# Four passes of an output projection computed during the last unit of attention

## The chip, the cores and the metric

The kernel runs on one core of one Trainium2 chip. The metric is the device time of one execution in microseconds. The kernel before took 1555.26 us, the median of three runs (1554.69 to 1557.81).

## The reference

The program is one transformer layer with normalisation behind each half: attention with relative position biases and a causal mask, then a layer of 48 experts, each of which picks its own tokens. The shapes are two sequences of 2048 tokens, 256 features and 16 heads of 16.

```python
# scores = q @ k / 4 + rel_bias[h, i - j], masked where j > i
attn = softmax(scores);  out = (attn @ v).reshape(b, t, d)
x = layernorm(x + out @ WO.T + bO)
logits = x @ Wr.T                              # 4096 tokens, 48 experts
vals, idx = top_k(logits.T, 128);  w = softmax(vals)
h = gelu(einsum('ecd,esdm->ecsm', x[idx], W1) + b1)
y = (einsum('ecsm,esmk->ecsk', h, W2) + b2).reshape(E, 128, 256) * w
x = layernorm(x + scatter_add(idx, y))
```

The change concerns the third of these lines, `x = layernorm(x + out @ WO.T + bO)`, and the order of the work around it.

## The kernel before

The program is written out engine by engine, with semaphores for every dependence, so the order on each engine is the order of the code. It has these stages: projections to queries, keys and values; attention in eight groups of four heads; the output projection with the first normalisation and the router's logits, in eight passes; the search for each expert's 128 largest logits on DVE; the experts; the last normalisation.

**Attention.** A group has 40 steps, in units of one block of 512 queries each: block 0 has 4 steps, block 1 has 8, block 2 has 12 and block 3 has 16, so block 3 is steps 24 to 39. A step takes 128 keys: PE computes four heads' scores into banks 0 to 3 (`scores`, L1412), adds the position bias by small matmuls where the keys lie near the queries (`add_bias`, L1423), ACT takes the exponentials of two heads at a time (L775), and PE sums the values of the step before (`values`, L1463) into bank 6. PE also computes each row's maximum half a group ahead, over a ring of three banks (`RING`, banks 4, 5 and 7), which DVE reads; for the last group this has ended by step 20, so in steps 20 to 39 of group 7 DVE and the ring are used for a block's end only. At a block's end DVE copies the sums (`take_output`), PE turns them (`turn_output`, L1480), DVE divides and writes the rows (`normalise`, L980), and SP stores them to `attended` in device memory.

**The eight passes.** Pass `i` covers 512 tokens: of each sequence `u` (0 and 1) the rows 128i to 128i + 127 and 1024 + 128i onwards, so passes 0 to 3 need query blocks 0 and 2 only, passes 4 to 7 blocks 1 and 3. For each `u`, SP loads the attended rows (`at_in`) and x (`xr`), 256 KB each; POOL adds the output bias to x (`xb`); PE turns the attended rows (`attended`, L1564), ACT copies them (`atT`), PE multiplies by WO (`project_out`, L1573), and DVE adds (`res`), takes mean and variance, and scales (`norm1`, L1052). The square root between them is ACT's (`root`). The scaled rows `x1` are stored by SP, turned by PE (`turn_x1`, L1583), copied by ACT (`x1T`) and multiplied by the router's weights (`route`, L1592); ACT keeps the logits. There is one buffer of `res` and `x1` for each `u`. PE runs pass `i`'s projection, then the transposes of pass i − 1's x1, the transposes of pass i + 1's attended rows and the router of pass i − 1. The first load waits until all attended rows are stored, and the search (L1100) waits for all logits. The expert weights that don't fit beside attention are loaded when the last x1 is stored.

A matmul of 32-bit operands appears in the trace as two instructions of each kind, so a pass's eight matmuls with WO are 16 there.

## Time and profile before

| stretch, us from the span's start | PE busy | ACT busy | DVE busy | granted clock |
|---|---|---|---|---|
| 1093.7 to 1111.3, end of attention and first pass | 9.33 of 17.60 | 1.83 | 3.16 | 0.71 |
| 1111.3 to 1161.3, the passes after it | 47.03 of 50.00 | 20.67 | 38.90 | 0.99 |
| 1161.3 to 1247.1, first search | 3.08 of 85.80 | 2.79 | 77.05 | 0.50 |
| 1247.1 to 1558.3, experts and last normalisation | 264.81 of 311.20 | 130.04 | 185.30 | 0.93 |

The profiled execution took 1560.67 us, of which 1558.3 are the span that the trace covers. A busy time is the sum of an engine's instructions in a stretch; the granted clock is TensorE's, 1.00 being 2.4 GHz and 0.50 being 1.2 GHz. The chain of work that ended last is followed back from the last instruction to what released each step; an engine can be busy in a stretch and not be on it. PE's matmuls are pipelined and their ends are modelled, so that starts say more than lengths.

### The profile page before, as it was taken

To read this page: it belongs to the slowest core of one execution; us is meant where nothing else is said; L and a number is where in the kernel's file an instruction comes from. 1 tells how busy PE (TensorE), PEld (TensorE's weight loads), DVE (VectorE), ACT (ScalarE), POOL (GpSimd) and SP (SyncE) were. 2 spreads that over 40 slices of the span, in tenths; PEclk is the share of its full clock that TensorE was granted. 3 is DMA by queue.
4 is the path that set the end of the run, shared out by engine and by line. 5 is a ranking of instruction groups with operands and counts; after the bars stand their busy time and mean duration, and the time that the engine had idled before them with its cause. 6 is when DMAs were issued, how large, how long until landed. Compare 5 with 4: busy or idle time off the path is not lost.

```text
span 1558.3 us, 31279 instructions
## 1 busy us (share of the span) xinstructions
PE 1363.0 (87%) x12240; PEld 663.4 (43%) x12240; DVE 1106.8 (71%) x3414; ACT 743.0 (48%) x1207; POOL 243.9 (16%) x296
## 2 busy tenths in 40 slices
PE   6898999999999999999999999999770099999980
PEld 4554333333333323333333333322660099999970
DVE  4478777777777777787778877860479878863336
ACT  2433555555555556466456456457330034444434
POOL 3322100000000000000000000000320134445434
PEclk9999999999999999999999999999885599999995
DMA  5876523122143112212212200000569268988858
GB/s 167 249 245 226 160 80 73 38 75 67 57 152 73 56 59 67 66 59 66 66 59 61 72 5 6 9 4 5 179 229 369 76 183 239 251 236 240 249 141 323
DMA packets 157043, 196.35 MB, mean 126 GB/s; under 512 B 29408, under 2 KB 117376, under 8 KB 155808
## 3 DMA queue, kind: packets, MB, share of 16 engines
q1 hardware_dynamic: 147680, 181.76, 37.9%
q0 software_dynamic: 9216, 12.59, 4.0%
q8 instruction: 97, 1.59, 0.4%
q14 instruction: 50, 0.41, 0.1%
HBM read 149.75 MB, written 48.75 MB: 127 GB/s over the span
## 4 chain that ended last, share of the span: by engine, by line
PE 74%; DVE 12%; ACT 6%; DMA 3%; issue 2%; SPq 1%; POOL 1%; ACTq 0%; DVEq 0%; POOLq 0%
PE banks L1471 15%; PE banks L1460 14%; PE banks L1418 14%; PE banks L1675 12%; PE banks L1432 5%; ACT probs L775 5%; PE banks L1690 3%; DVE dump L957 3%; PE banks L1392 2%; PE banks L1579 2%; DVE mpart L961 2%; DVE top_i L1102 1%; DVE top_v L1100 1%; DVE logits L1104 1%; PE banks L1483 1%
## 5 line engine op out<-in xcount | busy, mean ns | idle before, releaser
L775 ACT ACTIVATE probs<-banks 128x1024 f32<-128x1024 f32 (+3 forms) x640 | 538.2, 893 | 413.4 <-PE banks L1432 319.2
L957 DVE CUSTOM_DVE_ANT_0 dump<-banks,bq 128x512 f32<-128x512 f32 (+3 forms) x896 | 520.6, 630 | 144.3 <-PE banks L1460 142.3
L1460 PE MATMUL banks<-K,Q 96*128 96x512 bf16 (+3 forms) x1280 | 435.6, 351 | 17.8 <-DVE mpart L957 5.9
L1418 PE MATMUL banks<-Q,K 99*128 99x512 bf16 (+3 forms) x1280 | 402.2, 349 | 14.6 <-ACT probs L775 11.5
L1471 PE MATMUL banks<-probs,Vs 128*32 128x512 f32 (+3 forms) x2560 | 300.0, 541 | 0.2 <-ACT probs L775 0.2
L1460 PEld LDWEIGHTS banks<-K,Q 96*128 96x128 bf16 x1280 | 123.8, 97 | 320.0 <-DVE mpart L957 149.8
L961 DVE TENSOR_REDUCE mpart<-banks 128x1 f32<-128x512 f32 (+3 forms) x384 | 189.4, 551 | 53.3 <-PE banks L1460 52.8
L1675 PE MATMUL banks<-xgT,w 128*128 128x128 f32 x1536 | 195.9, 287 | 1.2 <-DVE xgT L1263 1.2
L1418 PEld LDWEIGHTS banks<-Q,K 99*128 99x128 bf16 x1280 | 121.4, 98 | 176.4 <-ACT probs L775 106.6
L1675 PEld LDWEIGHTS banks<-xgT,w 128*128 128x128 f32 x1536 | 186.8, 198 | 9.6 <-issue 9.6
L837 ACT ACTIVATE hid<-banks,b_c 128x128 f32<-128x128 f32 x384 | 109.4, 368 | 152.0 <-PE banks L1675 152.0
L633 POOL CAST m_parts<-negm 128x16 bf16<-128x16 f32 x32 | 6.3, 196 | 865.2 <-DVE negm L967 865.2
L1432 PE MATMUL banks<-bk,flip 64*32 64x512 f16 (+3 forms) x3584 | 104.2, 301 | 0.0
L1471 PEld LDWEIGHTS banks<-probs,Vs 128*32 128x32 f32 x2560 | 50.4, 108 | 92.3 <-issue 86.2
L1263 DVE COPY xgT<-banks 128x256 f32<-128x256 f32 x48 | 20.3, 423 | 87.9 <-PE banks L1663 87.9
L957 DVE DVE_READ_ACCUMULATOR2_ANT mpart<- 128x1 f32 x896 | 74.3, 83 | 0.0
L1392 PE MATMUL banks<-xT,WT 128*128 128x512 f32 x128 | 64.6, 636 | 0.9 <-ACT xT L740 0.7
L1432 PEld LDWEIGHTS banks<-bk,flip 64*32 64x32 f16 x3584 | 31.0, 88 | 67.2 <-issue 64.4
L1625 PE MATMUL banks<-ident,top_v 128*128 128x128 f32 x2 | 0.7, 374 | 63.1 <-DVE rev L1117 63.1
L745 ACT ACTIVATE parts<-banks,bqk_s 128x512 bf16<-128x512 f32 x32 | 22.0, 687 | 65.0 <-PE banks L1392 37.7
L1690 PE MATMUL banks<-hid,w 128*64 128x128 f32 x768 | 52.5, 279 | 0.0
L647 POOL TENSOR_TENSOR parts<-rest,parts 128x512 bf16<-128x512 f32 x32 | 36.7, 1158 | 94.6 <-ACT parts L750 94.6
(165 smaller groups left out, 1087.2 us busy)
## 6 DMA issues: line engine op xcount, KB each, us to landing
w<-L_ffn_W SPq DMA_DIRECT2D x48, 1024.0 KB, 6.0
bq<-bias_wide SPq DMA_DIRECT2D x8, 2048.0 KB, 8.5
w<-L_ffn_W SPq DMA_DIRECT2D x48, 256.0 KB, 9.4
v_groups<-v_st SPq DMA_DIRECT2D x8, 1024.0 KB, 7.7
Vs<-v_groups SPq DMA_DIRECT2D x8, 1024.0 KB, 4.9
q_split<-parts SPq DMA_DIRECT2D x48, 128.0 KB
k_split<-parts SPq DMA_DIRECT2D x48, 128.0 KB
Q<-q_split SPq DMA_DIRECT2D x32, 192.0 KB, 3.0
```

The lines of the kernel that those rows point to most:

```text
L647: nc.gpsimd.tensor_tensor(parts[:, j, 2], rest[:, j % 2], parts[:, j, 1], ALU.subtract).then_inc(s["s3_done"], 1)
L775: nc.scalar.activation(probs[:, kt % 2, half, :, q0:QB], ps[:, 2 * half:2 * half + 2, q0:QB], ACT.Exp).then_inc(s["exp_done"], 1)
L837: nc.scalar.activation(hid[:, n % 2, j, :], ps[:, 2 + 2 * (n % 2) + j // 4, (j % 4) * P:(j % 4 + 1) * P], ACT.Gelu, bias=b1_c[:, n, j:j + ...
L957: V.tensor_tensor_reduce(out=dump[:, place, 0:width], in0=bank[:, 0:width], in1=bq_of[p][:, h, col:col + width][:, ::-1], scale=1.0, scala ...
L961: V.reduce_max(dst, bank[:, 0:width], AX.X).then_inc(s["max_done"], 1)
L1392: last = mm(ps[:, 2 + j % 2, :], lhsT=WT[:, j // 2, it, (j % 2) * P:(j % 2 + 1) * P], rhs=xT[:, n % 2, it, :], start=it == 0, stop=it == D ...
L1418: last = mm(ps[:, h, q0:QB], lhsT=Ks[p][0:ROWS + MROWS, h, kt * P:(kt + 1) * P], rhs=Qs[p][0:ROWS + MROWS, h, qb * QB + q0:(qb + 1) * QB], ...
L1432: last = mm(ps[k0:k0 + 32, h, q0:q0 + band], lhsT=flip[64 * (h % 2):64 * (h % 2) + 64, :], rhs=bk_of[p][64 * (h % 2):64 * (h % 2) + 64, h ...
L1460: mm(ring_bank(g, (t, h))[:, 0:(hi - lo) * P], lhsT=Qs[p][0:ROWS, h, i * P:(i + 1) * P], rhs=Ks[p][0:ROWS, h, lo * P:hi * P], start=True, ...
L1471: last = mm(ps[32 * h:32 * h + 32, 6, q0:QB], lhsT=Vs_of[p][:, kt, h, :], rhs=probs[:, kt % 2, h // 2, h % 2, q0:QB], start=kt == 0, stop= ...
L1675: last = mm(ps[:, 2 + 2 * (n % 2) + m // 4, (m % 4) * P:(m % 4 + 1) * P], lhsT=w1_of[w][:, sl, it, :].rearrange("p (c j) -> p c j", j=2)[: ...
L1690: last = mm(ps[64 * side:64 * side + 64, 1, h * P:(h + 1) * P], lhsT=w2_of[w][:, sl, j * KO:(j + 1) * KO], rhs=hid[:, n % 2, 2 * sl + j, : ...
```

## The change

The first four passes (`EARLY`) are split into halves, one for each `u`. Steps 28 to 36 of the last group each end with a call of `early_pe` on PE: the transposes of half `k` and the projection of half `k - 1`, into the three ring banks. On DVE `early_dve` copies the transposes (ACT did that), adds the half before and takes its mean and variance. `res` and the statistics get four buffers, `x1` too. The variances of the four passes go through one square root and one reciprocal, and behind attention DVE scales the four passes in a row (`scale_rows`), while PE turns and routes them. SP loads the tokens of these passes once blocks 0 and 2 are stored, so ahead of the store of the last block, and the tokens of pass 4 behind the first two stores of x1. Passes 4 to 7 run as before. The new tiles lie where other tiles of a later stage are, and no other work changes its place.

```diff
+EARLY, EARLY_STEP = 4, 28
...
-        at_in = sc("at_in", [P, 2, 2, D], F32)
...
+        x1 = sc("x1", [P, EARLY, 2, 2, D], F32)
+        x1T = sc("x1T", [P, 2, 2, DT, PAIR], F32)
...
+        with ExitStack() as ls:
+            sl = sb_in(ls)
...
+            res = sl("res", [P, EARLY, 2, 2, D], F32)
...
-            store_att(7, 3, 1, 3)
-            for u in range(2):
-                sp.wait_ge(att_stored[u], 16 * 16)
...
+            sp.wait_ge(att_stored[0], 16 * 16)
             for u in range(2):
                 load_tokens(0, u)
-            next_tokens(1)
-            for i in range(0, PAIRS - 2):
+            for i in range(1, EARLY):
+                next_tokens(i)
+            store_att(7, 3, 1, 3)
+            for u in range(2):
+                store_x1(0, u)
+            sp.wait_ge(att_stored[1], 16 * 16)
+            next_tokens(EARLY)
+            for i in range(1, EARLY):
+                for u in range(2):
+                    store_x1(i, u)
+            next_tokens(EARLY + 1)
+            for i in range(EARLY, PAIRS - 2):
...
+            act.wait_ge(s["var_done"], 1)
+            nc.scalar.activation(std[:, :, :], var[:, :, :], ACT.Sqrt).then_inc(s["std_done"], 1)
+            turn_x1(0)
+            for i in range(1, EARLY):
+                turn_x1(i)
+                keep_logits(i - 1)
+            keep_logits(EARLY - 1)
+            turn_attended(EARLY)
+            turn_attended(EARLY + 1)
+            root(EARLY)
...
+            def sum_half(i, u, bank):
+
+                dve.wait_ge(s["y_ready"], 2 * i + u + 1)
+                dve.wait_ge(s["xb_done"], 2 * i + u + 1)
+                V.tensor_tensor(res[:, i % EARLY, u], bank.rearrange("p (v n) -> p v n", v=2), xb[:, u], ALU.add
+                                ).then_inc(s["res_done"], 1)
+
+            def mean_half(i, u):
+                dve.wait_ge(s["res_done"], 2 * i + u + 1)
+                for v in range(2):
+                    V.bn_stats(stats[:, i % EARLY, 2 * u + v], res[:, i % EARLY, u, v]).then_inc(s["ln_stats"], 1)
+                dve.wait_ge(s["ln_stats"], 4 * i + 2 * u + 2)
+                for v in range(2):
+                    V.bn_aggr(mv[:, i % EARLY, 2 * u + v], stats[:, i % EARLY, 2 * u + v]).then_inc(s["ln_aggr"], 1)
+
+            def early_dve(k):
+                if k < 2 * EARLY:
+                    dve.wait_ge(s["at_turned"], k + 1)
+                    V.tensor_copy(atT[:, k % 2].rearrange("p t c -> p (t c)"), ps[:, RING[k % 2], :]
+                                  ).then_inc(s["at_copied"], 1)
+                if k > 0:
+                    sum_half((k - 1) // 2, (k - 1) % 2, ps[:, RING[2], :])
+                    mean_half((k - 1) // 2, (k - 1) % 2)
+
...
+                    if g == GROUPS - 1 and EARLY_STEP <= t <= EARLY_STEP + 2 * EARLY:
+                        early_dve(t - EARLY_STEP)
...
+            dve.wait_ge(s["ln_aggr"], 4 * EARLY)
+            V.tensor_scalar(var[:, :, :], mv[:, :, :, 1], EPS, None, ALU.add).then_inc(s["var_done"], 1)
...
+            def scale_rows(i):
+                j = i % EARLY
+                for u in range(2):
+                    if i >= EARLY:
+                        dve.wait_ge(x1_stored[u], 16 * (i - EARLY + 1))
+                        dve.wait_ge(s["x1_turned"], 2 * (i - EARLY) + u + 1)
+                    for v in range(2):
+                        last = V.tensor_scalar(x1[:, j, u, v], res[:, j, u, v], mv[:, j, 2 * u + v, 0:1],
+                                               rstd[:, j, 2 * u + v:2 * u + v + 1], ALU.subtract, ALU.mult)
+                    last.then_inc(s["x1_done"], 1)
+
...
+            dve.wait_ge(s["std_done"], 1)
+            V.reciprocal(rstd[:, :, :], std[:, :, :]).then_inc(s["ln_rstd"], 1)
+            dve.wait_ge(s["ln_rstd"], 1)
+            for i in range(EARLY):
+                scale_rows(i)
+            for i in range(EARLY, PAIRS):
...
+            def turn_attended(i, u, bank):
+                pe.wait_ge(at_loaded[u], 16 * i + 16)
+                for it in range(DT):
+                    for v in range(2):
+                        last = tp(bank[:, it * PAIR + v * P:it * PAIR + (v + 1) * P],
+                                  at_in[:, u, v, it * P:(it + 1) * P], ident[:, :])
+                last.then_inc(s["at_turned"], 1)
+
+            def project_half(i, u, bank):
+                pe.wait_ge(s["at_copied"], 2 * i + u + 1)
+                for v in range(2):
+                    for it in range(DT):
+                        last = mm(bank[:, v * D:(v + 1) * D], lhsT=atT[:, u, it, v * P:(v + 1) * P],
+                                  rhs=WOT[:, it, :], start=it == 0, stop=it == DT - 1)
+                last.then_inc(s["y_ready"], 1)
+
+            def early_pe(k):
+
+                if k < 2 * EARLY:
+                    if k == 0:
+                        pe.wait_ge(s["att_done"], NQB * GROUPS - 1)
+                        pe.wait_ge(s["m_copied"], NQB * GROUPS)
+                    wait(pe, s["at_copied"], k - 1)
+                    turn_attended(k // 2, k % 2, ps[:, RING[k % 2], :])
+                if k > 0:
+                    wait(pe, s["res_done"], k - 1)
+                    project_half((k - 1) // 2, (k - 1) % 2, ps[:, RING[2], :])
 
...
+                    if g == GROUPS - 1 and EARLY_STEP <= t <= EARLY_STEP + 2 * EARLY:
+                        early_pe(t - EARLY_STEP)
...
-            pe.wait_ge(s["att_done"], NQB * GROUPS - 1)
+            pe.wait_ge(s["res_done"], 2 * EARLY)
...
+                first = 2 if i in (1, 3) else 4
...
-            attended(0)
-            project_out(0)
-            attended(1)
-            for i in range(1, PAIRS - 1):
+            turn_x1(0)
+            for i in range(1, EARLY):
+                turn_x1(i)
+                route(i - 1)
+            route(EARLY - 1)
+            attended(EARLY)
+            project_out(EARLY)
+            attended(EARLY + 1)
+            for i in range(EARLY + 1, PAIRS - 1):
```

PE in the last unit of attention. The first piece is before, step 36 and the start of step 37; banks are the eight PSUM banks, Q and K the operands of the scores, bk the biases, Vs the values.

```order
L1418 MATMUL banks<-Q,K 128x512 x4
L1432 MATMUL banks<-bk,flip 32x512 x16
L1471 MATMUL banks<-probs,Vs 32x512 x4
L1418 MATMUL banks<-Q,K 128x384 x4
L1432 MATMUL banks<-bk,flip 32x384 x16
```

The same place now, from the end of step 35 on, where at_in are attended rows and WOT is WO transposed.

```order
L1533 MATMUL banks<-ident,at_in 128x128 x4
L1541 MATMUL banks<-WOT,atT 128x256 x4
L1461 MATMUL banks<-Q,K 128x512 x4
L1475 MATMUL banks<-bk,flip 32x512 x16
L1514 MATMUL banks<-probs,Vs 32x512 x4
L1541 MATMUL banks<-WOT,atT 128x256 x4
L1461 MATMUL banks<-Q,K 128x384 x4
L1475 MATMUL banks<-bk,flip 32x384 x16
```

Between a step's sums of values and the next step's scores there now stand four transposes and four matmuls of the projection; in step 28 only the transposes, in step 36 only the projection.

PE behind attention, before: the turn of the last block's sums, and then the passes from the first on.

```order
L1483 MATMUL banks<-ident,o_sb 128x128 x4
L1569 MATMUL banks<-ident,at_in 128x128 x8
L1579 MATMUL banks<-WOT,atT 128x256 x8
L1569 MATMUL banks<-ident,at_in 128x128 x8
L1579 MATMUL banks<-WOT,atT 128x256 x8
L1588 MATMUL banks<-ident,x 128x128 x8
```

The same place now, where x are the scaled rows and WrT the router's weights.

```order
L1526 MATMUL banks<-ident,o_sb 128x128 x4
L1652 MATMUL banks<-ident,x 128x128 x16
L1663 MATMUL banks<-x1T,WrT 32x128 x16
L1652 MATMUL banks<-ident,x 128x128 x8
L1663 MATMUL banks<-x1T,WrT 32x128 x16
L1652 MATMUL banks<-ident,x 128x128 x8
L1663 MATMUL banks<-x1T,WrT 32x128 x32
L1533 MATMUL banks<-ident,at_in 128x128 x8
L1541 MATMUL banks<-WOT,atT 128x256 x8
```

The transposes and router matmuls of passes 0 to 3 stand together behind attention, and the first projection there is that of pass 4.

## Rows read from the trace of the kernel before

**Rows 1.** Busy time by stretch: length, PE, PEld, DVE, ACT, POOL, clock, DMA, GB/s.

```profile
1055.50:1093.70 38.20, 35.13 (x333) 8.04 (x332) 1.37 (x3) 28.46 (x33) 0.00 (x0) 1.00 0.02 4
```

**Rows 2.** Chain that ended last: start us, us, what; the unit's steps.

```profile
1064.89 1.95 ACT probs L775 x2
...
1078.77 0.60 PE banks L1418 x2
1079.38 0.34 PE banks L1432 x8
1079.73 1.95 ACT probs L775 x2
```

**Rows 3.** Timeline (start us, us, engine, line, operation): scores of that unit, PE.

```profile
1062.04 1.27 PE L1418 MATMUL banks<-Q,K 99*128 99x512 bf16 x4
...
1064.24 1.04 PE L1418 MATMUL banks<-Q,K 99*128 99x512 bf16 x4
...
1066.21 1.27 PE L1418 MATMUL banks<-Q,K 99*128 99x512 bf16 x4
...
1077.86 0.60 PE L1418 MATMUL banks<-Q,K 99*128 99x512 bf16 x2
...
1078.77 0.60 PE L1418 MATMUL banks<-Q,K 99*128 99x512 bf16 x2 [0.31 <-ACT probs L775]
...
1080.81 0.60 PE L1418 MATMUL banks<-Q,K 99*128 99x512 bf16 x2
```

**Rows 4.** Timeline, DVE: rows of queries 1024 to 1535, copy of the last sums.

```profile
1059.55 0.42 DVE L989 TENSOR_TENSOR att<-banks,recip 128x256 f32<-128x256 f32 x1
...
1093.75 0.69 DVE L978 COPY o_sb<-banks 128x512 f32<-128x512 f32 x1 [33.78 <-PE banks L1471]
```

**Rows 5.** Chain that ended last, from the end of attention on.

```profile
1096.07 1.94 DMA attended<-att
...
1099.01 4.40 DMA at_in<-attended
...
1104.57 5.60 PE banks L1579 x16
...
1110.64 0.59 ACT atT L792
1111.28 3.72 PE banks L1579 x16
```

**Rows 6.** Chain that ended last, one pass, and the search's first instruction.

```profile
1137.11 3.65 PE banks L1579 x16
1140.76 0.87 PE banks L1588 x8
1141.63 0.87 PE banks L1569 x8
1142.50 1.01 PE banks L1600 x32
...
1161.33 1.24 DVE top_v L1100
```

**Rows 7.** Busy time by stretch, two us each, columns as in rows 1.

```profile
1097.00:1099.00 2.00, 0.00 (x0) 0.00 (x0) 0.00 (x0) 0.00 (x0) 0.00 (x0) 0.89 0.25 64
...
1107.00:1109.00 2.00, 2.00 (x7) 1.61 (x6) 0.69 (x1) 0.00 (x0) 0.21 (x1) 0.55 0.72 211
...
1156.00:1158.00 2.00, 0.75 (x16) 0.42 (x4) 1.66 (x7) 0.53 (x3) 0.00 (x0) 1.00 0.00 0
...
1160.00:1162.00 2.00, 0.98 (x23) 0.53 (x12) 0.67 (x1) 1.21 (x3) 0.00 (x0) 0.50 0.89 295
```

**Rows 8.** Timeline: transposes at half and full clock, scaling of a pass.

```profile
1103.45 1.12 PE L1569 MATMUL banks<-ident,at_in 128*128 128x128 f32 x4 [1.38 <-DMA at_in<-attended]
...
1135.06 1.04 PE L1569 MATMUL banks<-ident,at_in 128*128 128x128 f32 x8
...
1137.49 1.38 DVE L1078 TENSOR_SCALAR x<-res,mv,rstd 128x256 f32<-128x256 f32 x4
```

More of the change, by code:

```diff
@@ L1069, in norm1 @@
-                dve.wait_ge(s["std_done"], i + 1)
-                V.reciprocal(rstd[:, :], std[:, :]).then_inc(s["ln_rstd"], 1)
-                dve.wait_ge(s["ln_rstd"], i + 1)
-                for u in range(2):
-                    if not (isinstance(i, int) and i == 0):
-                        dve.wait_ge(x1_stored[u], 16 * i)
-                        dve.wait_ge(s["x1_turned"], 2 * i + u - 1)
-                    for v in range(2):
-                        last = V.tensor_scalar(x1[:, u, v], res[:, u, v], mv[:, 2 * u + v, 0:1],
-                                               rstd[:, 2 * u + v:2 * u + v + 1], ALU.subtract, ALU.mult)
-                    last.then_inc(s["x1_done"], 1)
@@ L1082, in _ @@
-            norm1(0)
-            for i in range(1, PAIRS):
+                    mean_half(i, u)
+                dve.wait_ge(s["ln_aggr"], 4 * i + 4)
+                V.tensor_scalar(var[:, j], mv[:, j, :, 1], EPS, None, ALU.add).then_inc(s["var_done"], 1)
+                dve.wait_ge(s["std_done"], i - EARLY + 2)
+                V.reciprocal(rstd[:, j], std[:, j]).then_inc(s["ln_rstd"], 1)
+                dve.wait_ge(s["ln_rstd"], i - EARLY + 2)
+                scale_rows(i)
+            dve.wait_ge(s["std_done"], 1)
@@ L1594, in route @@
                 pe.wait_ge(s["x1_copied"], 2 * i + 2)
[L1595 to L1596 removed]
+                wait(pe, s["lg_copied"], 2 * i)
                 for x in range(2):
```

74 lines of the change are left out of this document (25 added, 49 removed).

## The prediction

> **What bounds the kernel now.** I read the engines' busy times by stretch first, then the chain of work that ended last, then the timeline where the chain changes hands, and last the granted clock in short stretches.
>
> By stretch, the last unit of attention (queries 1536 to 2047 of the last group, steps 24 to 39, 1055.5 to 1093.7 us) keeps PE at 35.1 of 38.2 us, ACT at 28.5 and DVE at 1.4 [rows 1]. PE's figure includes pipelined overlap, so the chain has to say who holds it. Outside the band of biases PE's scores start at 1062.04, 1064.24 and 1066.21: two steps in 4.17 us, in which ACT has its 2 × 1.95 of exponentials to do, and one step of 1.97 that PE fills by itself with no wait, so both engines are nearly full [rows 2, 3]. In a step with bias the chain is scores 0.60, bias 0.34, exponentials 1.95; PE's step is 1080.81 − 1077.86 = 2.95 long, and in it PE stands still: two score matmuls start at 1077.86 and the next two only at 1078.77, though two more take 1.04 − 0.60 = 0.44 [rows 2, 3]. DVE does nothing for 33.78 us before it copies the last sums [rows 4].
>
> After attention come eight passes of the output projection. Between the last attended rows (their store is issued at 1096.07) and the projection of the second pass (1111.28) lie 15.2 us, in which the chain is a store (1.94), token loads (4.40), transposes, and the first projection, 5.60 us at half clock [rows 5]. From there a pass is PE's alone: projection 3.65, two sets of transposes 0.87 each, router 1.01, in all 6.40 us, until DVE starts the search for the largest logits at 1161.33 [rows 6].
>
> **The change part by part.** One pass is two halves; a half is 4 transposes and 4 matmuls with WOT.
>
> Into attention. Eight halves go into steps 28 to 36. By the steady pass a half costs PE (3.65 + 0.87) / 2 = 2.26 us [rows 6]; eight are 18.1. They stand at the end of a step, where ACT has its exponentials to do, so PE's own waits for ACT are covered first: 0.23 in steps 29 to 31 (2.20 against 1.97 [rows 3]), and in the six steps 32 to 37 some 0.47 each, as in the band step shown (0.91 from the first pair to the second, less 0.44), together 2.8. So 18.1 − 3.0 = 15.1 us more. Steps become 1.97 + 2.26 = 4.2 us long without bias and about 4.7 with it, and PE alone sets them. Bounds: 13.6 if each of nine steps gives back 0.5, 18.1 if none gives anything back.
>
> Beside it, at no cost: DVE copies the transposes (0.69 for that shape [rows 4]), sums, and takes the statistics, one half in 4.2 us, where its share of a whole pass now fits into 6.40 [rows 6]. PE projects a half one step after it was turned, so a copy has a whole step. POOL's add of x and the output bias and the loads have two steps, 8.4 us, where a pair of loads took 4.40 [rows 5]. If one of these slips, PE stands by the slip, as the projection is ahead of the next scores in its queue, and ACT behind them. The first load is the tight one: the rows it needs are written at 1059.55 + 0.42 = 1059.97 [rows 4], stored 1.94 later, and at the end of attention both halves were there 5.4 us after the store landed (1103.41 − 1098.01 [rows 5]), which is 1067.4; the second half is wanted near 1068.7, the first near 1066.3. The first is issued first; were it as late as the second, PE would stand 1.1 us once. I take 0.
>
> Out of the passes. Four passes of 6.40 us leave the stretch between 1111.28 and 1161.33: −25.6 us. Their transposes of x1 and router matmuls are still to do, between the end of attention and the projection of the sixth pass, which takes the place of the second.
>
> The gap between. It was 15.2 us. DVE's reciprocal and the first scaling (a pass takes 1.38 [rows 8], a half 0.69) give PE its first x1 about 1.2 us after the attended rows; the square root waits for nothing on that path, since the variances are ready before the last copy. The four passes cost PE 4 × (0.87 + 1.01) = 7.5 at full clock and 0.7 of waiting for the first copies, so 9.4; the transposes of the fifth pass, 0.44 for a half, ACT's copy 0.59 and a hand-over of 0.2, its projection 3.65 and the transposes of the sixth, 0.87, make 15.2. At full clock this part therefore neither gains nor loses, and the loads of the fifth pass, issued behind the first two stores of x1, have some 7 us.
>
> The clock is the open term. Before, PE's last weighted sums ended at 1093.7 (DVE copies them from 1093.75 [rows 4]), only four transposes followed, and the granted clock fell from 2.4 to 1.2 GHz near 1098.6 (0.89 of the stretch 1097 to 1099 [rows 7]), 4.9 us later. It came back at 1108.8 (0.55 of the stretch to 1109), when the first projection had run 4.2 us of its 5.60 [rows 5, 7]. It fell again at 1160, after the last projection had ended and while PE had only transposes and router matmuls with gaps [rows 7]. In the changed kernel PE's last weighted sums end 2.3 us ahead of the attended rows, and transposes alone follow for 6 us. I take it that the clock falls 2.6 us after the attended rows and stays low through the transposes and router, until the projection of the fifth pass has run for some 4 us. At half clock four transposes last 1.12 where eight last 1.04 [rows 8], the double; a projection 5.60 against 3.65 [rows 5, 6]; the router is not shown there, its bounds are 1.01 and 2.02, and I take the double, as for the transposes, its nearest row. By 2.6 us the first 0.9 of the 7.5 is done, 6.6 remain and last 13.2, to 15.8; half the transposes 0.9, copy and hand-over 0.8, to 17.5; projection 5.6, to 23.1; transposes, 0.87 with the clock back, to 24.0. Against 15.2 this is +8.8 us, between 0 (full clock) and what the second rival gives.
>
> Matmuls that follow each other without a long wait for a DMA keep the clock, says the Trainium skill, "TensorE: Matmul & The Clock Gate", section "Loop structure matters more than you think". By that rule the changed kernel, which has no wait for a load behind attention, would stay at 2.4 GHz and the sum would be −10.5; the trace agrees with it at 1096 and not at 1160, where no load was waited for and the clock fell.
>
> Everything behind the search keeps its order and moves with it; its weights were and are loaded after the last store of x1.
>
> Sum: +15.1 − 25.6 + 8.8 = −1.7 us. The profiled execution took 1560.67 (span 1558.3), 5.4 above the median of 1555.26; the terms are differences inside it, so the forecast is 1555.26 − 1.7, about 1553.5, and 1559.0 for an execution like the profiled one.
>
> **The rivals.** First, the clock holds, or is back at once: 15.1 − 25.6 + 0 = −10.5, 1544.8. For it: at 1156 to 1158 PE was busy 0.75 of 2 us and the clock was still 1.00 [rows 7], and no load is waited for any more. Against it: two falls in this trace, both with transposes at their end.
>
> Second, and slower: the half clock outlasts the projection of the fifth pass. Before, it took 4.2 of 5.6 us to come back, so a little more is enough. A pass at half clock costs 1.95 more in the projection, 1.74 in its transposes, 1.0 in the router, 4.7 in all. One such pass gives −1.7 + 4.7 = +3.0, 1558.3; two give 1563. From 0.4 of a pass on, the kernel is slower than before. Against it: the projections are the one work in which the clock did come back [rows 5, 7].
>
> Third, a half is dearer inside attention than in a pass: nothing given back (18.1), and the first load late (1.1): −1.7 + 3.0 + 1.1 = +2.4, 1557.7. For it: the rows of a half come from a stretch in which nothing of other shapes stands between. Against it: PE's waits in the band steps are plain, and a half has no wait of its own there.
>
> **How the numbers follow.** Forecast 0.65, full clock 0.17, longer half clock 0.11, dearer halves 0.07. What a measurement of this kernel can tell from no change is 0.2%, 3.1 us. The forecast's own error is some 3 us (1.5 on the halves, 2 on when the clock falls and returns, 1 on the router), so 1550.5 to 1556.5; it is faster by over 3.1 in a third of its weight, and within in nearly all the rest. With the first rival wholly faster: 0.22 + 0.17, about 0.40 faster; slower 0.02 from the forecast, 0.08 and 0.04 from the others, 0.14; the same 0.46. The range runs from 1546, a little above the full clock, to 1558.5, one pass at half clock.
>
> **What would show it.** Right: score matmuls of steps 29 to 36 start 4.2 to 4.8 us apart, with ACT waiting for PE; attended rows written 15 us later than before, near 1111; the granted clock falls within 5 us of that and returns in the first projection behind it; four sets of x1 transposes and router matmuls ahead of three steady passes of 6.4 us; the search starts 1 to 3 us earlier. Wrong: a granted clock of 1.00 throughout behind attention (first rival), projections of two passes at 5.6 us (second), PE waiting for at_in or atT in steps 28 to 36, or halves of over 2.5 us (third).

## The result, and the profile after

The changed kernel takes 1546.4 us, the median of four runs (1543.9 to 1547.4), where the kernel before took 1556.3 beside it: a ratio of 0.9934 with a 95% interval of 0.9912 to 0.9957, or 9.9 us less (6.7 to 13.7). The forecast was 1.7 us less, under the 3.1 us that it took for the least that can be told from no change. Timed again with the experiments it came to 0.9938 (0.9924 to 0.9951).

The profiled execution took 1546.3 us, with a span of 1543.9. The two profiles are set side by side between four points that both have: the attended rows of the second last unit (DVE, ahead of the change), the attended rows of the last unit, the first steady projection (second pass before, sixth pass after), and the start of the search. DVE's last instruction for such rows takes 0.42 us: the second row of the table runs from start to start of it, the third from its end. (PE is TensorE, DVE VectorE, ACT ScalarE, POOL GpSimd and SP SyncE.)

| stretch | before, us | after, us | difference | forecast |
|---|---|---|---|---|
| start to the attended rows of the second last unit | 1059.55 | 1057.30 | −2.2 | 0 |
| from there to those of the last unit | 36.06 | 50.50 | +14.4 | +15.1 |
| their end to the first steady projection | 15.25 | 17.87 | +2.6 | +8.8 |
| that projection to the search | 50.05 | 24.86 | −25.2 | −25.6 |
| search to the end of the span | 397.0 | 393.0 | −4.0 | 0 |

Two of these points after, the attended rows of the last unit and the search's first instruction, in DVE's timeline:

```profile
1107.80 0.42 DVE L1005 TENSOR_TENSOR att<-banks,recip 128x256 f32<-128x256 f32 x1
...
1150.95 1.23 DVE L1143 MAX8 top_v<-logits 128x8 f32<-128x1024 f32 x1 [3.68 <-ACT logits L815]
```

The first row of the table holds nothing of the change; in twelve other profiles of either order it lies between 1054.5 and 1063.3. The other four make −12.2 us.

**Attention.** The chain of waits of the changed kernel in the middle of the last unit (start, length, engine and line; L1461 scores, L1514 values, L1533 the transposes of a half, L1541 its projection):

```profile
1071.24 1.73 PE banks L1541 x8
1072.97 0.87 PE banks L1461 x4
1073.84 1.00 PE banks L1514 x8
1074.83 0.59 PE banks L1533 x4
1075.42 1.73 PE banks L1541 x8
```

Where ACT's exponentials and PE took turns in the chain before [rows 2], PE now follows PE. A step without bias is 1075.42 − 1071.24 = 4.18 us long, and the halves cost 0.59 + 1.73 = 2.32 each. No wait for a load or a copy stands in this chain.

**The gap.** PE behind attention, in the timeline (start, length, line, operation, tiles; in brackets the idle time before it and what ended it):

```profile
1106.77 0.63 PE L1526 MATMUL banks<-ident,o_sb 128*128 128x128 f32 x4 [0.91 <-DVE o_sb L994]
1109.30 3.10 PE L1652 MATMUL banks<-ident,x 128*128 128x128 f32 x16 [1.90 <-DVE x L1103]
1112.33 1.89 PE L1663 MATMUL banks<-x1T,WrT 128*32 128x128 f32 x32
...
1115.17 1.08 PE L1663 MATMUL banks<-x1T,WrT 128*32 128x128 f32 x32
...
1121.19 3.69 PE L1541 MATMUL banks<-WOT,atT 128*128 128x256 f32 x16 [0.33 <-ACT atT L800]
...
1126.09 3.69 PE L1541 MATMUL banks<-WOT,atT 128*128 128x256 f32 x16
```

The attended rows are done at 1108.22. The first router set lasts 1.89 us, the next ones 1.08: the clock is low in the first and full afterwards. The same by stretches of 2 us (length, then busy time and instructions of PE, PE's weight loads, DVE, ACT and POOL, then the granted clock, DMA share and GB/s):

```profile
1108.00:1110.00 2.00, 0.70 (x5) 0.57 (x6) 1.96 (x7) 0.04 (x1) 0.00 (x0) 1.00 0.28 68
1110.00:1112.00 2.00, 2.00 (x12) 1.77 (x11) 2.00 (x8) 1.55 (x3) 0.00 (x0) 0.65 0.87 273
1112.00:1114.00 2.00, 2.00 (x34) 1.38 (x32) 1.67 (x6) 1.02 (x3) 0.00 (x0) 0.50 0.91 305
1114.00:1116.00 2.00, 2.00 (x48) 1.67 (x40) 0.00 (x0) 1.43 (x4) 1.28 (x1) 0.99 0.86 271
```

0.65 means that 0.6 of the first 2 us were still at 2.4 GHz: the clock fell at 1110.6, 2.4 us behind the attended rows, and rose at 1114.0. In between PE had x1 transposes and router matmuls; the first projection starts 7 us after the rise.

**The end.** In the kernel before two of DVE's small instructions in the last normalisation took 2.3 us instead of 0.16; in the changed kernel none did. The experiments on it show the rows.

### The profile page after: what moved, and what is told of

The parts are those of the page before. It is cut to its first block, busy times and chain, and to the rows that moved or that the text cites. A ratio compares the mean times of both kernels' runs of the same rounds, so it can differ in the third digit from the quotient of the medians.

```text
span 1543.9 us, 31271 instructions
## 1 busy us (share of the span) xinstructions
PE 1358.1 (88%) x12240; PEld 661.2 (43%) x12240; DVE 1106.5 (72%) x3416; ACT 739.6 (48%) x1196; POOL 243.9 (16%) x296
## 4 chain that ended last, share of the span: by engine, by line
PE 74%; DVE 14%; ACT 5%; DMA 3%; issue 2%; SPq 1%; POOL 1%; ACTq 0%; DVEq 0%; POOLq 0%
PE banks L1514 16%; PE banks L1503 14%; PE banks L1461 14%; PE banks L1743 12%; PE banks L1475 5%; ACT probs L783 4%; DVE dump L973 4%; PE banks L1758 3%; DVE mpart L977 2%; PE banks L1435 2%; PE banks L1541 2%; DVE top_i L1145 1%; DVE top_v L1143 1%; DVE logits L1147 1%; PE banks L1526 1%
## 5 line engine op out<-in xcount | busy, mean ns | idle before, releaser
L1461 PE MATMUL banks<-Q,K 99*128 99x512 bf16 (+3 forms) x1280 | 401.0, 349 | 12.7 <-ACT probs L783 9.8
L1514 PE MATMUL banks<-probs,Vs 128*32 128x512 f32 (+3 forms) x2560 | 300.0, 541 | 0.2 <-ACT probs L783 0.2
L1461 PEld LDWEIGHTS banks<-Q,K 99*128 99x128 bf16 x1280 | 122.9, 98 | 166.2 <-ACT probs L783 93.0
L1514 PEld LDWEIGHTS banks<-probs,Vs 128*32 128x32 f32 x2560 | 50.4, 108 | 92.3 <-issue 86.2
```

Of the source, the lines that this page charges most:

```text
L1461: last = mm(ps[:, h, q0:QB], lhsT=Ks[p][0:ROWS + MROWS, h, kt * P:(kt + 1) * P], rhs=Qs[p][0:ROWS + MROWS, h, qb * QB + q0:(qb + 1) * QB], ...
L1514: last = mm(ps[32 * h:32 * h + 32, 6, q0:QB], lhsT=Vs_of[p][:, kt, h, :], rhs=probs[:, kt % 2, h // 2, h % 2, q0:QB], start=kt == 0, stop= ...
```

## The experiments

All ratios are to the kernel before, timed beside each kernel. "Gap" is the time from the end of the last attended rows to the first steady projection.

**The changed kernel again.** No edit.

> The changed kernel as it stands, timed beside the others so that they can be set against it on one chip. If the first timing was right: 9 to 10 us below the kernel before, 1545 to 1547 us. Both theories below speak of the granted clock behind attention. Theory A: the clock comes back wherever PE runs without gaps, whatever the instructions are, so it is low for a few us behind the attended rows and full again while PE turns and routes the first four passes. Theory B, the one of the prediction: it comes back only in a projection. The profile of this run should show the fall 2 to 3 us behind the attended rows and the return again (A: 3 to 4 us later, ahead of the projection of the fifth pass; B would have it in that projection, near 15 us later).

Measured: 1548.2 us, ratio 0.9938 (0.9924 to 0.9951). The last unit took 50.51 us, the gap 18.66, the passes 25.15, the rest 393.1. The attended rows ended at 1107.45, and the first projection behind them starts at 1121.21:

```profile
1107.00:1108.00 1.00, 0.00 (x0) 0.00 (x0) 0.94 (x4) 0.00 (x0) 0.00 (x0) 0.79 0.00 0
...
1114.00:1115.00 1.00, 1.00 (x12) 1.00 (x8) 0.00 (x0) 0.41 (x2) 0.70 (x1) 0.80 0.81 278
```

So the clock fell near 1107.6, already 0.1 us behind the attended rows, and was back near 1114.4, after 6.8 us, still among transposes and router matmuls and ahead of any projection. A low stretch that was 3.4 us longer made the gap 0.8 longer.

**PE kept busy through the end of attention.**

```diff
             values(7, 1, 3, 15)
+            filler(2)        # matmuls of no use with WOT, into bank 0
             pe.wait_ge(s["res_done"], 2 * EARLY)
             turn_output(7, 3, ps[:, RING[len(LAST) % 3], :])
+            filler(4)
```

> Six matmuls of no use are added on PE around the last transposes of attention, 2 ahead of turn_output and 4 behind it, 0.43 us each, so that PE does not stand still while DVE copies, divides and scales. Theory A (PE's idle time sets the fall, and PE at half clock sets the gap): the granted clock stays at 1.00 from attention to the end of the passes; the gap from the attended rows to the projection of the fifth pass shrinks from 17.9 to 15.5 to 16.5 us, so 1.5 to 2 us less than the changed kernel, 1544.5. Rival: the gap is set by DVE's scaling and ACT's copies; then the clock holds and the time is that of the changed kernel within 0.5 us, or longer by up to 0.9 where the two matmuls delay turn_output.

Measured: 1546.0 us, ratio 0.9922 (0.9909 to 0.9934), which the interval doesn't part from the changed kernel. By stretches the clock held:

```profile
1114.00:1126.00 12.00, 11.02 (x175) 8.42 (x174) 5.59 (x18) 7.53 (x18) 2.56 (x2) 1.00 0.84 266
1126.00:1140.00 14.00, 11.68 (x91) 9.57 (x91) 8.98 (x30) 4.06 (x11) 5.10 (x4) 1.00 0.71 223
```

Yet the gap is 17.73 us, from 1114.17 to 1131.90, in the profiled execution, which is the slowest of seven (1554.1 us). PE's timeline shows where the gain went:

```profile
1125.75 3.69 PE L1541 MATMUL banks<-WOT,atT 128*128 128x256 f32 x16 [0.33 <-ACT atT L800]
1130.01 0.66 PE L1533 MATMUL banks<-ident,at_in 128*128 128x128 f32 x4 [0.57 <-DMA at_in<-attended]
1131.40 0.66 PE L1533 MATMUL banks<-ident,at_in 128*128 128x128 f32 x4 [0.74 <-DMA at_in<-attended]
1131.90 3.62 PE L1541 MATMUL banks<-WOT,atT 128*128 128x256 f32 x16
```

The projection of the fifth pass starts 11.6 us behind the attended rows instead of 13.0, so the full clock gave 1.4 back. Then PE waits for the rows of the sixth pass, which can be loaded only when those of the fifth are turned, as `at_in` has one buffer for each sequence. With the clock at 2.4 GHz throughout, the gap of this execution is no shorter. The loads of the sixth pass also took longer: issued at 1125.01, right behind six stores of x1 that had kept the DMA engines busy (a share of 1.09 from 1124 to 1125), the first let PE go on 5.0 us later. In the changed kernel they were issued at 1120.46, with a share of 0.22 from 1120 to 1121, and PE did not wait for them 4.3 us later. The passes behind the gap took 26.7 us here (24.9 there). The median of the timing is nevertheless 2.2 us below that of the changed kernel beside it; as the intervals overlap, a gain of this size is neither shown nor excluded. Both expectations hold in a part: the clock held, and something else set the gap; but it was neither DVE's scaling nor ACT's copies.

**Forty-eight transposes of no use** behind the second x1 set:

```diff
                 turn_x1(i)
+                if i == 1:
+                    for _ in range(48):
+                        tp(ps[:, 0, 0:P], ident[:, :], ident[:, :])
                 route(i - 1)
```

> The changed kernel with 48 transposes of no use on PE behind the second set of x1 transposes, ahead of the first router matmuls. Theory A (the half clock ends wherever PE runs without gaps, whatever the instructions are): the granted clock falls near the attended rows as before, and is back at 1.00 within 3.4 to 7 us while PE has transposes alone; the 48 take some 7 us in all, and the search comes 5 to 7 us later than in the changed kernel. Theory B, of the prediction (only a projection brings the clock back): the clock is 0.50 through all 48 transposes, 10.7 us, and through the router matmuls, until the projection of the fifth pass; the search comes 13 us or more later.

Measured, one execution: 1551.4 us; the search starts 47.7 us behind the attended rows, 5.0 more than in the first profile of the changed kernel. PE's stretches and the added group (L1675):

```profile
1112.00:1114.00 2.00, 2.00 (x12) 2.00 (x11) 1.60 (x5) 1.18 (x2) 0.00 (x0) 0.50 0.96 312
1114.00:1116.00 2.00, 2.00 (x18) 2.00 (x17) 0.00 (x0) 0.00 (x0) 1.27 (x1) 0.88 0.92 304
1116.00:1118.00 2.00, 2.00 (x21) 2.00 (x19) 0.00 (x0) 0.00 (x0) 0.00 (x0) 1.00 1.02 354
```
```profile
1112.66 6.30 PE L1675 MATMUL banks<-ident 128*128 128x128 f32 x48
```

The clock rose near 1114.5, while PE had done nothing but transposes since the end of attention. That a projection is needed for it is refuted. The 48 took 6.3 us, where the half clock throughout would have made some 10.4, an estimate from twice the 0.87 us that eight take at full clock [rows 6].

**Turns and router one after the other**, so that PE waits for ACT's copy in each pass:

```diff
-            turn_x1(0)
-            for i in range(1, EARLY):
+            for i in range(EARLY):
                 turn_x1(i)
-                route(i - 1)
-            route(EARLY - 1)
+                route(i)
```

(and the same order for ACT's copies).

> The changed kernel with the first four passes' x1 turned and routed strictly one after the other on PE, so that PE waits for ACT's copies in each pass (some 0.7 us) where it had the next transposes to do. Theory A (gaps on PE keep the clock low): the clock stays at 0.50 beyond 7 us, up to the projection of the fifth pass; the four passes take 14 to 18 us instead of 10 to 11 and the kernel is 4 to 8 us slower than the changed one, 1552 to 1556. Rival (router matmuls alone bring it back, gaps of 0.7 us do not matter): back within 3.4 to 7 us of the fall; only the waits are added, 4 x 0.7, part of them hidden behind the load of the sixth pass: 0.5 to 2.5 us slower than the changed kernel.

Measured: 1549.9 us, ratio 0.9953 (0.9938 to 0.9969); 3 us over the version with the moved tiles (below), timed on the same chip, with intervals that overlap. The gap is 23.9 us. PE and the clock:

```profile
1113.58 1.97 PE L1650 MATMUL banks<-ident,x 128*128 128x128 f32 x8
1116.22 1.93 PE L1661 MATMUL banks<-x1T,WrT 128*32 128x128 f32 x32 [0.68 <-ACT x1T L806]
...
1127.50 3.69 PE L1539 MATMUL banks<-WOT,atT 128*128 128x256 f32 x16 [0.33 <-ACT atT L800]
```
```profile
1111.00:1122.00 11.00, 8.97 (x105) 7.06 (x108) 2.97 (x10) 4.12 (x10) 2.54 (x2) 0.50 0.81 269
...
1124.00:1126.00 2.00, 1.33 (x35) 0.96 (x33) 0.00 (x0) 1.14 (x3) 0.00 (x0) 0.98 0.00 0
```

With a wait of 0.68 us in each pass the clock stayed low for some 13.6 us, and rose near 1124.1, still 3.4 us ahead of a projection. The gap that I had forecast for the changed kernel, 24.0, is what this order gives. The order in which PE takes the next transposes before the router matmuls is worth 6 us of the gap in these profiles: four waits of 0.67 us are 2.7 of it, and the rest goes with the longer low clock. Between the medians it is the 3 us named. The kernel's time rose by less than theory A had said, and by more than its rival.

**A quarter of the work in the halves**: one of four transposes and one of four matmuls, so three quarters of the output projection of passes 0 to 3 are left out.

```diff
-                for it in range(DT):
-                    for v in range(2):
+                for it in range(DT if i >= EARLY else 1):
+                    for v in range(2 if i >= EARLY else 1):
```

(and the same for the matmuls of `project_half`).

> The eight halves inside attention do 1 of their 4 transposes and 1 of their 4 matmuls with WOT; three quarters of the output projection of passes 0 to 3 are left out, all waits, loads, copies and sums stay. Theory A (attention is longer by PE's own work in the halves, less PE's waits): a half falls from 2.26 to some 0.58 us, eight cost 4.6, less the 3 that PE's waits give back, so the attended rows are written only some 2 us later than before instead of 14.4: 12 to 12.5 us less than the changed kernel, about 1534. Rival (part of the 14.4 is waiting for the loads of the tokens, the copies on DVE or the banks): what is left is over 5 us, so less than 9.5 us are saved, and PE is seen waiting for at_in or atT in these steps.

Measured: 1533.5 us, ratio 0.9848 (0.9834 to 0.9862). The last unit takes 37.74 us, 1.7 longer than before, where the full halves make it 14.4 longer. A half's PE instructions in the timeline:

```profile
1065.69 0.33 PE L1533 MATMUL banks<-ident,at_in 128*128 128x128 f32 x1
1065.86 0.60 PE L1542 MATMUL banks<-WOT,atT 128*128 128x256 f32 x2
1066.29 1.03 PE L1461 MATMUL banks<-Q,K 99*128 99x512 bf16 x4
```

By the starts a half is 0.60 us. Eight are 4.8, of which 3.1 are given back by waits of PE that were there before. So attention is longer by PE's own work, and nothing else is seen in it: the loads, DVE's copies and sums and POOL's adds, all still there, are hidden.

**The kernel before with a bridge**: 12 matmuls of no use behind the last transposes.

```diff
             turn_output(7, 3, ps[:, RING[len(LAST) % 3], :])
+            filler(12)
```

> The kernel before, with 12 matmuls of no use on PE behind the last transposes of attention (5.2 us), so that PE has work while the attended rows are stored and the first tokens loaded. It measures what the half clock cost in the gap of the kernel before, whose first projection took 5.60 us against 3.65. Theory A (the clock stays where PE has few gaps): the granted clock stays at 1.00 or falls for less than 5 us; first projection 3.65 to 4.2, gap from the attended rows to the second projection 15.2 becomes 12.5 to 13.5; 1.5 to 2.7 us faster than before. Theory B (the fall came from the missing projection and the 5.2 us end ahead of the loads): clock falls all the same, no change within 1 us. Were it A, the changed kernel's gain over such a kernel would be some 7 to 8 us rather than 10.

Measured: 1557.8 us, ratio 0.9994 (0.9984 to 1.0004). In the profile the clock held and the first projection shrank from 5.60 us [rows 5]:

```profile
1094.00:1102.00 8.00, 5.80 (x30) 4.70 (x29) 0.34 (x1) 0.59 (x1) 1.26 (x1) 1.00 0.49 149
```
```profile
1101.52 0.66 PE L1574 MATMUL banks<-ident,at_in 128*128 128x128 f32 x4 [1.61 <-DMA at_in<-attended]
1102.02 3.62 PE L1584 MATMUL banks<-WOT,atT 128*128 128x256 f32 x16
```

The gap was 12.46 us, where four profiles of the kernel before's order have 13.8 to 15.3. From the attended rows to the search it took 62.9, the others 63.8 to 65.5, so 0.9 to 2.6 less; the timings allow at most 2.5. The step of the mechanism is seen, its worth in the kernel's time is not: it is between nothing and 2.5 us.

**A version that may beat both**: the square root and the scaling of passes 0 to 2 in attention, PE's first x1 transposes ahead of `turn_output`.

```diff
+                    if g == GROUPS - 1 and qb == NQB - 1 and kt == 12:
+                        act.wait_ge(s["var_done"], 1)
+                        nc.scalar.activation(std[:, 0:3], var[:, 0:3], ACT.Sqrt).then_inc(s["std_done"], 1)
...
+            for i in range(3):
+                for u in range(2):
+                    store_x1(i, u)
             store_att(7, 3, 1, 3)
...
+            turn_x1(0)
+            turn_output(7, 3, ps[:, RING[len(LAST) % 3], :])
```

> A version that may beat both: the square root of passes 0 to 2 is taken within the last unit of attention (ACT, at the start of step 36's exponentials), DVE scales these three passes there, x1 lies elsewhere, PE turns the first x1 while DVE copies the last sums, and the first three passes' x1 are stored ahead of the last attended rows. Theory A (the gap behind attention is PE's order and its wait for DVE's scaling, and the clock): PE has work through the end of attention, so the clock stays at 1.00, and the projection of the sixth pass starts 12.5 to 14 us behind the attended rows instead of 17.9; attention is up to 2 us longer, since ACT changes its table twice, 1.28 each; 3 to 5 us less than the changed kernel. Rival (the gap is set by the loads of passes 4 and 5, as the single buffer of at_in allows no earlier ones): the gap stays over 15 us and the kernel is within 2 us of the changed one.

Measured: 1545.0 us, ratio 0.9916 (0.9895 to 0.9937), not parted from the changed kernel. Its profiled execution, the slowest of its six, has a gap of 18.9 us, though the last unit is no longer (50.45) and the router matmuls are done 7 us behind the attended rows. PE then waits 4.33 us for the rows of the fifth pass, and the clock falls 0.2 us after this wait (0.81 from 1123 to 1124), so that the projection takes 5.07 us:

```profile
1123.39 0.94 PE L1547 MATMUL banks<-ident,at_in 128*128 128x128 f32 x4 [4.33 <-DMA at_in<-attended]
1124.11 5.07 PE L1555 MATMUL banks<-WOT,atT 128*128 128x256 f32 x16
```
```profile
1105.99 3.59 SPq L552 DMA_DIRECT2D normed<-x  x6
1111.47 0.36 SPq L462 DMA_DIRECT2D attended<-att  x1
1115.41 0.36 SPq L547 DMA_DIRECT2D at_in<-attended  x1
```

On SP's queue six stores of x1 stand ahead of the store of the attended rows. That store, issued at 1111.47, lets the loads go only at 1115.41, 3.9 us later; before it took 1.94 [rows 5]. This execution is 6.9 us above the median of the six, so the gap of the others may be shorter.

**The same with the stores behind the loads.** SP stores the attended rows, loads the fifth pass, and only then stores x1, one or two passes at a time.

```diff
-            for i in range(3):
-                for u in range(2):
-                    store_x1(i, u)
             store_att(7, 3, 1, 3)
             sp.wait_ge(att_stored[1], 16 * 16)
             next_tokens(EARLY)
-            for u in range(2):
-                store_x1(3, u)
+            for i in range(2):
+                for u in range(2):
+                    store_x1(i, u)
             next_tokens(EARLY + 1)
...
```

> The version with the square root and the scaling of passes 0 to 2 within attention, in which the stores of x1 are issued behind the loads of the tokens of pass 4, two and one pass at a time, where six of them stood ahead of the last attended rows. Theory A (there the store of the attended rows, 3.9 us, and the second load of pass 4, 7 us, stood behind those stores): pass 4's rows are in 7 to 7.5 us behind the attended rows, PE does not wait more than 0.5 us for them, the clock stays at 1.00, and the projection of the sixth pass starts 13 to 14.5 us behind the attended rows (17.9 in the changed kernel, 18.9 with the stores ahead); search some 4 us earlier, and 3 to 5 us less than the changed kernel. Rival (the loads take this long for another reason, or the loads of pass 5, which need pass 4's rows turned, are late next): 15.5 us or more, and less than 2 us gained.

Measured: 1544.6 us, ratio 0.9920 (0.9906 to 0.9933). The clock is 1.00 from attention to the end of the passes, and PE's timeline has:

```profile
1113.61 0.66 PE L1550 MATMUL banks<-ident,at_in 128*128 128x128 f32 x4 [0.66 <-DMA at_in<-attended]
1114.11 3.62 PE L1558 MATMUL banks<-WOT,atT 128*128 128x256 f32 x16
...
1119.74 0.66 PE L1550 MATMUL banks<-ident,at_in 128*128 128x128 f32 x4 [1.49 <-DMA at_in<-attended]
1120.23 3.62 PE L1558 MATMUL banks<-WOT,atT 128*128 128x256 f32 x16
```

The gap is 14.9 us; the loads of both passes are late by 0.66 and 1.49. From the attended rows to the search it takes 40.0 us, the changed kernel 41.9 to 43.8 in three profiles. So the stretch is 2 to 4 us shorter, and the ratio, 0.992 against 0.9934 and 0.9938, points the same way by 2 to 3 us, with intervals that overlap. Its median is the lowest of all complete versions, but the version with the stores ahead has a ratio as low (0.9916, 0.9895 to 0.9937), so that what the later stores are worth in the kernel's time is not shown. It is faster than the kernel before by 10.4 to 14.6 us.

**The place of the last tiles.** 4272 bytes free ahead of `fin`.

```diff
+        fin_gap = sc("fin_gap", [P, 1068], F32)
         fin = sc("fin", [P, CHUNKS, FT, D], F32)
```

> The changed kernel with 4272 bytes left free ahead of the tiles of the last normalisation, so that these lie at the addresses that they had in the kernel before. From the search to the end the profiles so far took 397.0 and 396.7 us in the order of the kernel before and 393.0 to 393.1 four times in that of the changed kernel; the difference is in two of DVE's small instructions of the last normalisation that take 2.3 us instead of 0.16 while POOL adds. Theory C (the place of the tiles decides it, so 4 us of the measured gain are not the projection's): search to end 397, and the kernel 3 to 4 us slower than the changed one, 1551 to 1552. Rival (it is chance, or follows from when the stage starts): 393 again and no change within 1 us.

Measured: 1546.8 us, ratio 0.9931 (0.9907 to 0.9954); search to end 392.2, all shifts 0.16 us. The place of the tiles alone isn't the cause.

**The kernel before, a second profile.**

> The kernel before once more, for a second profile of it. From the search to the end its first profile took 397.0 us, where eight profiles with the changed order took 392.1 to 393.7; two of DVE's small instructions of the last normalisation (L1331) took 2.3 us instead of 0.16 in it. Theory C (the kernel before has this stall as a rule, so some 4 us of the measured gain are won behind the search): 396.5 to 397.2 us and two such instructions again. Rival (chance of one execution): 392 to 393.5 and none.

Measured: 1555.9 us, search to end 396.6. POOL's adds (L731) and DVE's shifts (L1331):

```profile
1527.43 4.79 POOL L731 TENSOR_TENSOR fin<-fin,fin_odd 128x1024 f32<-128x1024 f32 x2 [0.20 <-DMA fin_odd<-summed_odd]
```
```profile
1527.37 0.16 DVE L1331 SCALAR_TENSOR_TENSOR fshift<-fmv,frstd 128x4 f32<-128x4 f32 x1
...
1529.92 2.32 DVE L1331 SCALAR_TENSOR_TENSOR fshift<-fmv,frstd 128x4 f32<-128x4 f32 x1
...
1534.92 2.31 DVE L1331 SCALAR_TENSOR_TENSOR fshift<-fmv,frstd 128x4 f32<-128x4 f32 x1
```

The two adds follow each other with 0.1 us between them; the second starts 4.79 − 2.35 = 2.44 us behind the first, near 1529.9. The shift of 1529.92 lasts as long as this add. Two such stalls are in all three profiles with the kernel before's code here (397.0, 396.7 with the bridge, 396.6), in none of nine with the changed kernel's order (392.1 to 393.7), whose adds there start 0.2 us after the end of the one before:

```profile
1521.91 2.35 POOL L739 TENSOR_TENSOR fin<-fin,fin_odd 128x1024 f32<-128x1024 f32 x1 [0.22 <-DMA fin_odd<-summed_odd]
1524.48 2.35 POOL L739 TENSOR_TENSOR fin<-fin,fin_odd 128x1024 f32<-128x1024 f32 x1 [0.23 <-DMA fin_odd<-summed_odd]
```
```profile
1524.39 0.16 DVE L1374 SCALAR_TENSOR_TENSOR fshift<-fmv,frstd 128x4 f32<-128x4 f32 x1
```

Here the shift, at 1524.39, is 0.09 us ahead of the add at 1524.48, and goes through.

**The adds held back in the kernel before, first try.**

```diff
                 pool.wait_ge(acc_loaded[c], 32)
+                if c > 1:
+                    pool.wait_ge(s["fin_shift"], c - 1)
```

> The kernel before, in which POOL's third and later add of the last normalisation each waits until DVE has written the shift of the chunk two before (fin_shift), as the adds and shifts came in turn anyway in the profiles of the changed kernel. Theory C (DVE's shift stands behind POOL's add in the kernel before as a rule, and this costs 4 us of its time): all eight L1331 take 0.16 us, search to end 393, 3.5 to 4.5 us faster than before, ratio about 0.9975. Rival (the stall is chance, or POOL's wait delays the adds by as much): no change within 1 us.

Measured: 1564.6 us, ratio 1.0045 (1.0031 to 1.0060): slower. The wait was one chunk too early. The shift of chunk c − 2 needs the statistics of chunk c − 1, so each add waited for the whole chain on DVE:

```profile
1527.78 2.35 POOL L733 TENSOR_TENSOR fin<-fin,fin_odd 128x1024 f32<-128x1024 f32 x1 [2.34 <-DVE fshift L1333]
```

It tells nothing for or against the stall, except that all shifts took 0.16 us.

**Second try**, one chunk later (`c > 2`, `c - 2`).

> The kernel before, in which POOL's fourth and later add of the last normalisation waits until DVE has written the shift of the chunk three before, which is the turn in which adds and shifts came in the profiles of the changed kernel (the first try waited for the shift of two before, and put every add behind a whole set of statistics: 405.6 us from the search to the end). Theory C (in the kernel before two shifts stand behind an add, and this costs about 4 us): all eight L1333 take 0.16 us, the adds come 2.5 to 2.6 us apart, search to end 392.5 to 393.7 where three profiles of the kernel before's order took 396.6 to 397.0, and 3 to 4.5 us faster than before, ratio 0.997 to 0.998. Rival (the wait delays the adds by as much as it saves): 396 to 397 and no change within 1 us.

Measured: 1553.6 us, ratio 0.9980 (0.9969 to 0.9992), so 3.1 us faster than before (1.2 to 4.8). Search to end 393.5, all shifts 0.16:

```profile
1527.29 2.35 POOL L733 TENSOR_TENSOR fin<-fin,fin_odd 128x1024 f32<-128x1024 f32 x1 [0.45 <-DVE fshift L1333]
```
```profile
1529.78 0.16 DVE L1333 SCALAR_TENSOR_TENSOR fshift<-fmv,frstd 128x4 f32<-128x4 f32 x1
```

The adds came 2.8 us apart and not 2.5 to 2.6, so the wait took back a part of what it saved. The two stalls thus cost the kernel before some 3 us (3.1 to 3.5 by the profiles, 1.2 to 4.8 by the timing), and none of the nine profiles with the changed kernel's order has them. Why two of the adds in the kernel before start some 0.1 us sooner after the one before than those of the changed kernel, with the same instructions, stays open; the place of the tiles alone doesn't explain it.

## Why the prediction missed

The forecast was 1.7 us of gain and the measurement 9.9; the measured time lies near the lower end of the range, and on the side that had 0.40. Step by step:

**Attention, +15.1: right, 14.4.** The mechanism (PE alone sets the steps, ACT waits) is in the chain, and the experiment with a quarter of the work excludes the others. Its two sizes were both a little off and partly cancelled: a half is 2.32 us, not 2.26, so eight are 18.6; and PE's waits gave back 18.6 − 14.4 = 4.2, not 3.0. The bound for a late first load was not needed (its own rows add up to 1067.3, not 1067.4, and so to 1.0 us, not 1.1).

**Passes, −25.6: right, −25.2.** Two projections and what lies between them are as before: 1132.47 − 1126.09 = 6.38 us a pass.

**The clock's fall: right. Its return: wrong, and this is the step that failed first.** The clock fell 2.4 us behind the attended rows (forecast 2.6). That the moment came so close is luck: in other executions it fell 0.1 and 1.4 us behind them (the changed kernel again, and with the moved tiles), and 0.5 us ahead of their end (the added transposes). That it "stays low through the transposes and router, until the projection of the fifth pass has run for some 4 us" was taken from the one return in the trace before, near the end of a projection of 5.6 us [rows 5, 7], with PE's long wait for the loads ahead of it. That row showed when the clock came back, not that the projection was what brought it. In the changed kernel PE has transposes and router matmuls without a gap, and the clock was back 3.4 us after the fall; in the run with added transposes it came back among transposes alone; with waits of 0.68 us in each pass it took 13.6 us, and rose ahead of a projection again. The Trainium skill, "TensorE: Matmul & The Clock Gate", section "Loop structure matters more than you think", has matmuls without a long wait for a DMA keep the clock. Here it fell though no load was waited for, so its rule alone would also have missed the fall; that the clock stayed at 1.00 in the bridge, where added matmuls filled PE's pauses, agrees with it. The cost was mis-sized with it: full clock brought the projection of the fifth pass 1.4 us forward and that of the sixth 0.1, where the sum had 8.8.

**The gap at full clock, 15.2: wrong too, by 2.5.** The run with the bridge has the clock at 1.00 and still a gap of 17.7. Turning and routing four passes takes 9.1 us on PE where I had 8.2; and from the end of the fifth pass's projection to the start of the sixth's 2.5 us pass where I had 0.87, as the sixth pass waits for its rows. The prediction asked whether the loads of the fifth pass are in time and not those of the sixth, which share its buffer. So the first rival (the clock holds, 1544.8) comes near the measured time without being its cause: the clock did fall, and at full clock its gap, as the bridge shows it, would have been 2.5 us longer than it said. In the sum the gap gave +2.6 where I had +8.8.

**"Everything behind the search keeps its order and moves with it": wrong by 4.0.** The order is kept, but DVE and POOL meet at other moments; without the two stalls the kernel before itself is 3.1 us faster. No term, bound or rival of the prediction held this.

So 6.2 us of the miss in the profiles are the gap, 4.0 the end, and 0.3 are the other two terms together (0.7 in favour, 0.4 against): −1.7 − 6.2 − 4.0 − 0.3 = −12.2. The medians moved by 9.9, and by 9.8 beside the experiments. A part of the difference is that the gap of the first profile before was the longest of four: over four profiles of the order before and three of the changed kernel, attended rows to search are 64.8 and 42.8 us on the mean, which makes 14.4 − 22.0 − 4.0 = −11.6. The last 1.7 us are within what single executions differ by.

The third rival (dearer halves, a late first load) is refuted by the attention chain, the second (half clock beyond the fifth pass) by the rise at 1114. The changed kernel does what its description says.

## What to carry to other kernels

A row that shows when a state ended doesn't show what ended it: where a forecast hangs on a cause seen once, its size should be bounded by the other reading, here 0 to 8.8 us, and the chance divided between the two readings. After a wait is removed, follow each single buffer one load further than the pass that one looks at. And a stage that is "only moved" can still gain or lose a few microseconds when two of its engines use a thing in turn; its rows are worth a look before it is put at nothing.

## What the hardware showed

A DVE instruction of 0.16 us on two small tiles took 2.3 us, the length of the POOL add that had started just ahead of it, and passed freely when it came 0.09 us earlier than the add. The Trainium skill, "SBUF — State Buffer", section "SBUF: two separate sides", describes this as a lock: GpSimd and a DVE instruction with two inputs in SBUF share a pair of ports, and whoever starts first holds it for its whole instruction. The trace agrees: 2.32 us beside 2.35 for the add. Two such meetings in a chain of eight were worth 3.1 us (1.2 to 4.8) of the kernel's time.

A DMA that is waited for can be slower behind stores that nobody waits for. In one profile of each order: with six stores of x1 on the same queue ahead of it, the store of the attended rows took 3.9 us until its loads could go, without them 1.96 (1105.36 to 1107.32 in the version with the stores behind).
